# One-core spectral tower: a mode-major layout of the weights for the mode products, and its copies shared out anew between ScalarE, VectorE and GpSimd

## The edit

The weight tile in `ws` changes from output-major inside a block of 8 modes, where the 128 moving columns of a mode lie 8 elements apart, to mode-major, where they are adjacent. ScalarE copies the weights. VectorE copies the data and both parts of the exchanged copy. GpSimd keeps only the clearing of the constant zero part. The waits for the two semaphores that fall away are dropped.

```diff
--- before.py
+++ after.py
@@ -340,8 +340,6 @@
         w_in = [sem(f"w_in{i}") for i in range(2)]
         x1_in = [sem(f"x1_in{i}") for i in range(2)]
         x0_laid = sem("x0_laid")
-        x1_laid = sem("x1_laid")
-        x2_laid = sem("x2_laid")
         w_laid = sem("w_laid")
         added_up = sem("added_up")
         sums_chain = sem("sums_chain")
@@ -367,11 +365,6 @@
 
             return mix_base(l)[g % 3] + (g % 3 == 0) + g // 3 + 1
 
-        def lay(tile, half):
-
-            return tile.rearrange("p (n m) -> p n m", m=MODES)[:, :, half * 32:(half + 1) * 32]\
-                .rearrange("p n (h m) -> p h n m", m=8)
-
         def lay_x(tile, half):
 
             return tile.rearrange("p (b m) -> p m b", m=MODES)[:, half * 32:(half + 1) * 32]
@@ -380,9 +373,13 @@
 
             return tile.rearrange("p (m h b) -> p h m b", h=2, b=B)[:, h]
 
+        def lay_w(tile, half):
+
+            return tile.rearrange("p (o m) -> p m o", m=MODES)[:, half * 32:(half + 1) * 32]
+
         def laid_w(tile, which):
 
-            return tile.rearrange("p (k u o m) -> p k u o m", k=4, u=2, o=C)[:, :, which]
+            return tile.rearrange("p (m u o) -> p u m o", u=2, o=C)[:, which]
 
         def pass_base(l):
             return [b + m for b, m in zip(mix_base(l), MIX_USES)]
@@ -646,7 +643,7 @@
                 for c in range(CH):
                     if c + 2 < CH:
 
-                        for laid in (x0_laid, x1_laid, x2_laid, w_laid):
+                        for laid in (x0_laid, w_laid):
                             sp.wait_ge(laid, l * HALVES + 2 * (c + 1))
                         load(c + 2)
                     store(c)
@@ -933,10 +930,10 @@
                     at = half % 2
                     if half < 2:
                         pe.wait_ge(pw_spread, 2 * l + half + 1)
-                    for laid in (x0_laid, x1_laid, x2_laid, w_laid):
+                    for laid in (x0_laid, w_laid):
                         pe.wait_ge(laid, l * HALVES + half + 1)
                     x = xs2[at].rearrange("p (k m n) -> p k m n", k=4, m=8)
-                    w = ws[at].rearrange("p (k n m) -> p k m n", k=4, m=8)
+                    w = ws[at].rearrange("p (k m n) -> p k m n", k=4, m=8)
                     for k in range(4):
                         g = 4 * half + k
                         slot = g % 3
@@ -1213,7 +1210,7 @@
                 def spread(at):
 
                     dve.wait_ge(pw_cleared, 2 * l + at + 1)
-                    src = pwm[0:C, 0:C].unsqueeze(1).unsqueeze(3).to_broadcast([C, 4, C, 8])
+                    src = pwm[0:C, 0:C].unsqueeze(1).to_broadcast([C, 32, C])
                     dve.tensor_scalar(laid_w(ws[at], 1)[0:C], src, 2.0, None, ALU.mult).then_inc(pw_spread, 1)
 
                 def staged(half):
@@ -1228,7 +1225,10 @@
                 def lay_x0(half):
 
                     staged(half)
-                    dve.tensor_copy(laid_x(xs2[half % 2], 0), lay_x(xst[half // 2 % 2], half % 2)).then_inc(x0_laid, 1)
+                    src = lay_x(xst[half // 2 % 2], half % 2)
+                    dve.tensor_copy(laid_x(xs2[half % 2], 0), src)
+                    dve.tensor_copy(laid_x(xs2[half % 2], 1)[C:P], src[0:C])
+                    dve.tensor_scalar(laid_x(xs2[half % 2], 1)[0:C], src[C:P], -1.0, None, ALU.mult).then_inc(x0_laid, 1)
 
                 def product(g):
 
@@ -1558,15 +1558,15 @@
             def run_mix(l):
                 act.wait_ge(arena_free, l + 1)
 
-                def lay_x1(half):
+                def lay_w0(half):
 
                     c = half // 2
                     if half % 2 == 0:
-                        act.wait_ge(x1_in[c % 2], 2 * 16 * (l * (CH // 2) + c // 2 + 1))
+                        act.wait_ge(w_in[c % 2], 16 * (l * (CH // 2) + c // 2 + 1))
                     if half >= 2:
                         g = 4 * (half - 2) + 3
                         act.wait_ge(filled[g % 3], block_fills(l, g))
-                    act.mul(laid_x(xs2[half % 2], 1)[0:C], lay_x(xst[c % 2], half % 2)[C:P], -1.0).then_inc(x1_laid, 1)
+                    act.copy(laid_w(ws[half % 2], 0), lay_w(wst[c % 2], half % 2)).then_inc(w_laid, 1)
 
                 def take_block(g):
 
@@ -1582,10 +1582,10 @@
                         act.wait_ge(added_up, l * BLOCKS // 2 + (g - 4) // 2 + 1)
                     act.activation(sqr[g % 4].rearrange("p (m o) -> p m o", m=8), v, ACT.Square).then_inc(m_taken, 1)
 
-                lay_x1(0)
+                lay_w0(0)
                 for half in range(HALVES):
                     if half + 1 < HALVES:
-                        lay_x1(half + 1)
+                        lay_w0(half + 1)
                     for g in range(max(4 * half - 1, 0), 4 * half + 3):
                         take_block(g)
                 take_block(BLOCKS - 1)
@@ -1660,20 +1660,6 @@
                 for at in range(2):
                     pool.memset(laid_w(ws[at], 1)[C:P], 0.0).then_inc(pw_cleared, 1)
                 pool.wait_ge(pw_cleared, 2 * (l + 1))
-                for half in range(HALVES):
-                    c = half // 2
-                    if half % 2 == 0:
-                        pool.wait_ge(w_in[c % 2], 16 * (l * (CH // 2) + c // 2 + 1))
-                    if half >= 2:
-                        g = 4 * (half - 2) + 3
-                        pool.wait_ge(filled[g % 3], block_fills(l, g))
-                    if half % 2 == 0:
-                        pool.wait_ge(x1_in[c % 2], 2 * 16 * (l * (CH // 2) + c // 2 + 1))
-                    pool.tensor_copy(laid_w(ws[half % 2], 0), lay(wst[c % 2], half % 2)).then_inc(w_laid, 1)
-                    pool.wait_ge(w_laid, l * HALVES + half + 1)
-                    pool.tensor_copy(laid_x(xs2[half % 2], 1)[C:P], lay_x(xst[c % 2], half % 2)[0:C])\
-                        .then_inc(x2_laid, 1)
-                    pool.wait_ge(x2_laid, l * HALVES + half + 1)
 
             for l in range(LAYERS):
                 run_mix(l)
```

## The computation

```python
def _spectral_conv(h, w1, w2):
    xf = jnp.fft.rfft2(h)
    top = jnp.einsum('bixy,ioxy->boxy', xf[:, :, :M1, :M2], w1)
    bot = jnp.einsum('bixy,ioxy->boxy', xf[:, :, -M1:, :M2], w2)
    ...
    return jnp.fft.irfft2(of, s=(h.shape[-2], h.shape[-1]))
for l in range(LAYERS):                      # 4 layers, h is 64 images x 64 channels x 64 x 64
    sc = _spectral_conv(h, w1r[l] + 1j * w1i[l], w2r[l] + 1j * w2i[l])
    pw = jnp.einsum('bihw,oi->bohw', h, pw_w[l]) + pw_b[l][None, :, None, None]
    y = sc + pw
    ...                                      # batch norm over (0, 2, 3), then gelu
```

## Baseline

| | |
|---|---|
| time, median of 3 (lowest, highest) | 5467.59 us (5449.31, 5468.35) |
| profiled execution: its own time, and its span | 5476.03 us, span 5474.2 us |
| mean granted TensorE clock | 0.933 |
| busy: PE, PEld, DVE, ACT, POOL | 5040.9, 3600.8, 2052.3, 1968.0, 527.6 us |
| first and last mode product | 266.1, 4222.1 us |
| one chunk's `wst` load (2048 KB), issue to landing, median | 19.0 us |
| one half of a chunk's `xst` load (1024 KB), issue to landing, median | 12.5 us |
| `wst<-w_modes`, `xst<-a_d`, `m_d<-mo`: DMA issues | 32 of 2048 KB, 64 of 1024 KB, 64 of 1024 KB |
| L1578 ACT copy, L1583 ACT square, L1580 ACT copy, one | 0.574, 0.599, 0.210 us |
| L1243 DVE product, one | 0.69 us |

### Its profile

How to read it: one execution, slowest core, us unless ns; L and a number is a source line. 1 busy time by engine, 2 the same in 40 slices (tenths; PEclk the granted TensorE clock), 3 DMA queues, 4 the chain that set the end, 5 groups by cost and what they waited for, 6 DMA issues and landing times.

```text
span 5474.2 us, 128479 instructions
## 1 busy us (share of the span) xinstructions
PE 5040.9 (92%) x51573; PEld 3600.8 (66%) x51573; DVE 2052.3 (37%) x2953; ACT 1968.0 (36%) x2017; POOL 527.6 (10%) x172
## 2 busy tenths in 40 slices
PE   4799999999799899999699999999699999997877
PEld 2277677777577677777577677777577555554853
DVE  2033333333223444444333333333233333333547
ACT  0254232333244233333254333333254555554320
POOL 0143000000044000000143000000143000000000
PEclk6599899999899999999799999999799999998778
DMA  4664476667663788878754788888763333333320
GB/s 89 172 173 132 126 161 140 157 161 160 160 197 124 200 234 234 231 231 232 185 173 132 212 231 231 233 232 232 195 173 131 110 116 113 110 115 69 72 53 8
DMA packets 751612, 881.23 MB, mean 161 GB/s; under 512 B 391395, under 2 KB 592355, under 8 KB 742731
## 3 DMA queue, kind: packets, MB, share of 16 engines
q1 hardware_dynamic: 751499, 879.63, 59.0%
HBM read 428.67 MB, written 348.05 MB: 142 GB/s over the span
## 4 chain that ended last, share of the span: by engine, by line
PE 86%; DVE 3%; DMA 3%; SPq 3%; issue 2%; ACT 1%; POOL 0%; POOLq 0%; DVEq 0%; ACTq 0%
PE ps L945 18%; PE ps L739 12%; PE ps L807 10%; PE ps L801 7%; PE ps L840 7%; PE ps L822 7%; PE ps L828 6%; PE ps L777 5%; PE ps L847 4%; PE ps L795 3%; PE ps L927 2%; PE ps L855 2%; SPq L609 2%; DMA wst<-w_modes 1%; PE ps L1014 1%
## 5 line engine op out<-in xcount | busy, mean ns | idle before, releaser
L945 PE MATMUL ps<-ws,xs 128*128 128x128 f32 x4096 | 986.1, 414 | 90.7 <-POOL xs L1674 90.7
L945 PEld LDWEIGHTS ps<-ws,xs 128*128 128x128 f32 x4096 | 839.9, 209 | 284.4 <-issue 191.9
L1522 ACT ACTIVATE hh<-ps,mom 128x1024 f32<-128x1024 f32 x512 | 596.2, 1202 | 550.0 <-PE ps L807 550.0
L807 PEld LDWEIGHTS ps<-con,gt 64*128 64x128 f32 x8192 | 509.3, 191 | 417.3 <-issue 390.1
L1132 DVE COPY d<-ps 128x512 f32<-128x512 f32 x392 | 268.9, 686 | 1109.9 <-PE ps L828 854.6
L1505 ACT COPY d<-ps 128x1024 f32<-128x1024 f32 x98 | 185.9, 1897 | 1295.0 <-PE ps L840 1295.0
L807 PE MATMUL ps<-con,gt 64*128 64x128 f32 x8192 | 609.0, 289 | 0.0
L828 PEld LDWEIGHTS ps<-ht 128*64 128x64 f32 x12288 | 424.9, 138 | 221.7 <-issue 221.7
L840 PE MATMUL ps<-con,d1t 128*128 128x64 f32 x3136 | 387.5, 284 | 89.5 <-DMA d1t<-d 89.1
L840 PEld LDWEIGHTS ps<-con,d1t 128*128 128x128 f32 x3136 | 373.8, 199 | 98.1 <-issue 91.1
L828 PE MATMUL ps<-ht 128*64 128x64 f32 x12288 | 423.9, 222 | 0.0
(11 more groups left out here) (183 smaller groups left out, 5184.0 us busy)
## 6 DMA issues: line engine op xcount, KB each, us to landing
h_d<-hh SPq DMA_DIRECT2D x384, 512.0 KB, 6.3
hp<-h_d SPq DMA_DIRECT2D x384, 512.0 KB, 4.8
d1t<-d SPq DMA_DIRECT2D x1568, 64.0 KB
xst<-a_d SPq DMA_DIRECT2D x64, 1024.0 KB, 12.5
wst<-w_modes SPq DMA_DIRECT2D x32, 2048.0 KB, 19.0
m_d<-mo SPq DMA_DIRECT2D x64, 1024.0 KB, 5.8
mt<-m_d SPq DMA_DIRECT2D x128, 512.0 KB, 4.9
a_d<-d SPq DMA_DIRECT2D x384, 128.0 KB, 3.5
```

The source lines that it names most:

```text
L807: mm = pe.matmul(o[:, t * 512 + i * P:t * 512 + (i + 1) * P], gt[r, (4 * k + i) * P:(4 * k + i + 1) * P], ew_m[r, :], start=False, stop=(i ...
L945: mm = pe.matmul(ps[slot][:, m * P:(m + 1) * P], x[:, k, m], w[:, k, m], start=True, stop=True)
L1522: act.activation(hh[:, cols], o[:, :], ACT.Gelu, bias=shift_v, scale=scale_v).then_inc(freed[slot], 1)
```

## On the chip

Run time went down by 4.0%.

| | before | after |
|---|---|---|
| time, median (lowest to highest) | 5467.59 us (5449.31 to 5468.35) | 5241.59 us (5231.17 to 5249.72) |
| profiled execution, span | 5474.2 us | 5239.7 us |
| first to last mode product, four stages | 273.9, 273.8, 273.8, 273.9 us | 223.3, 220.1, 217.9, 222.2 us |
| mean granted TensorE clock | 0.933 | 0.911 |

The ratio is 0.9596 (95% interval 0.9555 to 0.9636): 226 us faster. Of the 234.5 us between the two spans, 1095.4 - 883.5 = 212 us lie between the first and the last mode product of the four stages; the other 22 us lie outside the stages' products, 20 of them before or between the stages. A round is four blocks, 64 rounds in all, so the mean round fell from 17.1 to 883.5 / 64 = 13.8 us.

A forecast was written before the change was run, and what follows sets the result against it. TensorE sets the pace in the mode-product stages; the change uncovers VectorE, whose product the sums await. 64 x (17.3 - 11.5) = 371 us, plus some 2 us a stage, less 30 us: 5467 - 340 = 5127 us, range 5045 to 5230.

The forecast's parts named there:

- A record of the product falls from 0.241 to 0.124 us: In the four mode-product stages, a TensorE record falls from 0.241 to 0.124 us, so two blocks take 4.0 us.
- The step from 64 columns to 128: The mode product was priced at the 0.124 us of L840, an f32 product with half the columns but the same load.
- The round is set by VectorE's product behind three laid tiles: In each round the next sums wait for VectorE's product after three tiles, 6.4 us; the round takes about 11.5 us.
- first term of the round: VectorE lays three strided tiles at 1.9 us each with GpSimd idle, then 0.7 us for its product: 6.4 us.
- The reserve of 0.5 us a round: About 0.5 us a round, 30 us in all, given back from the forecast gain for contention.
- second term of the round: After VectorE's product, TensorE's sums take 1.0 us and two blocks 4.0 us in each round.
- its way to end slower: New stalls drop TensorE's clock to 0.5: record 0.248 us, round nearly 20 us, kernel about 5635 us; slower at 0.02.
- The loads stay hidden: Loads need 19 us, get about 29 us of three shorter rounds and should mostly stay hidden, though asking for 270 GB/s.
- ScalarE stays below: In each round ScalarE, 4.4 us for laying and 5.1 us for its blocks, stays below the round's about 11.5 us.
- a shorter start of the four stages: At the start of the four mode-product stages, some 2 us a stage is gained.

## Review

### Why the direction was right and the time 115 us too low

**Main cause of the gain.** The 128 weight columns of a mode, read by TensorE as the moving operand, lay 32 bytes apart and are now adjacent. The busy time of the mode products fell from 986.1 to 569.5 us. With this layout alone, on top of the kernel before, the kernel took 5075.2 us against 5463.5 us; with the new shares of the copies alone it took 5439.7 us and the products again 986.1 us. So the gain is the layout's. The new shares are worth 24 us by themselves, all outside the products, and together with the layout they cost: the changed kernel is 5241.6 - 5075.2 = 166 us slower than the layout alone.

**A record of the product falls from 0.241 to 0.124 us (forecast).** Right where the clock is up: 32 records in 3.84 us are 0.120 us each. Over the whole kernel the mean was 569.5 / 4096 = 0.139 us; the rest is the lower clock, told below. The step from 64 columns to 128, which the forecast took to cost nothing beside the same weight load, did cost nothing: in the changed kernel the records of the mode product and those of the product with 64 columns have the same median duration, 275 ns. The page "SBUF — State Buffer" of the Trainium skill, in its section "Door 1: The DMA port swizzle", says that SBUF is read in lines of 16 bytes and that accesses that each cross to a new line pay a penalty. At 32 bytes apart every f32 element was on a new line. The runs agree, with 0.241 us a record at 32 bytes apart and 0.120 us adjacent; no run tried another distance.

**The round is set by VectorE's product behind three laid tiles (forecast).** The mechanism is right: TensorE's sums wait for a product that VectorE computes only after it has laid its tiles. With that product put ahead of the laying on VectorE, and the copy and square of its block ahead on ScalarE, no work removed, the kernel fell from 5241.6 to 5023.4 us and a steady round from 14.4 to about 10.6 us.

**Step that failed, first term of the round: three tiles at 1.90 us each, "where GpSimd is out of the way".** GpSimd was idle and the tiles of the round from 1537.37 us took 2.48, 2.28 and 1.88 us, 6.7 us and not 5.7. The slow 2.57 us of before were put down to the wrong neighbour. The first two tiles ran beside ScalarE's copy, which reads with the same step of 256 bytes; the third ran after it and was not slow. In all six traces each tile over 2.1 us ran beside such a copy of ScalarE, and the tiles without one took 1.86 to 2.08 us. The trace of before had such a case without GpSimd, whose first copy of the stage began at 259.9 us (timeline, start us, us):

```profile
254.34 2.36 DVE L1231 COPY xs<-xst 128x2048 f32<-128x2048 f32 x1 [9.60 <-DMA xst<-a_d]
254.40 7.68 ACT L1569 ACTIVATE xs<-xst 64x2048 f32<-64x2048 f32 x2 [19.55 <-DMA xst<-a_d]
```

The 1.90 us that the forecast took as its price came from the next tile, at 258.43 us. It too ran beside a copy of ScalarE and was fast all the same; why is open. The term was 1.0 us a round too small, and 53 of the 64 rounds had the two slow tiles. The reserve of 0.5 us a round took up about half of it.

**Step that failed, second term of the round: "then sums 1.0 and two blocks 4.0".** This priced the work behind the stand at full clock. With a stand of 2.9 us in each round the granted clock fell to 0.5 once a round, and sums and blocks took 1.9 + 4.6 us in the round from 1537.37 us, 1.6 us more than at full clock, and up to 7.7 us together in others. The mean clock between a stage's first and last product was 0.86. With that stand filled by products that nobody reads, the mean was 0.98 or 0.99, sums and blocks took 1.0 + 3.84 us and the kernel 5158.5 us, 83 us less, although TensorE did more. This is the larger part of the miss of 115 us. The forecast had named the clock as its way to end slower, but priced only a permanent fall (5635 us), not one in each round. The page "TensorE: Matmul & The Clock Gate" of the Trainium skill, in Part 1, says that the throttled state is the default and activity releases it; the trace agrees: behind the stand that ended at 1544.97 us the clock was 0.53 and then 0.64 in two windows of 2 us with TensorE busy, and 1.00 from 1549.0 us on.

**The loads stay hidden (forecast).** Right: with 11.1 us a round, the layout alone moved the same data faster than the changed kernel; in the changed kernel a load held the laying for 2.8 us in one early round of the second stage and not at all in its later ones.

**ScalarE stays below (forecast).** Right in the changed kernel, by a small margin. Its copy took 4.7 us, not 4.4, and its copy and square of the block were ready 5.7 us into the round, 1.0 us ahead of VectorE. In the kernel with the layout alone, where VectorE lays one tile, ScalarE is the one that holds the product.

**Sum.** The forecast's terms add up to 371 us for the rounds, 8 for a shorter start of the four stages and 30 given back: 371 + 8 - 30 = 349 us, or 5118 us. It wrote 340 and 5127, as if the 8 us were not there; that slip is small beside the miss. A round was put at 5.7 + 0.7 + 1.0 + 4.0 + 0.1 = 11.5 us. Measured, in the round from 1537.37 to 1551.51 us, it was 6.7 for the tiles, 0.8 to the sums, 1.9 for them and 4.7 for the two blocks: 14.1 us. From first to last product the four stages gained 212 us where the forecast had 341, and outside them the profiled run gained 22 us where it had 8. So the miss lies in the rounds, in the two terms above, and a gain outside the rounds that was not forecast made it smaller.

### What to carry to other kernels

When a bottleneck engine is made faster, look next at what stands in program order ahead of the instruction that frees its buffer: here 6.7 us of copies stood ahead of a 0.7 us product, and the order alone was worth 218 us. Price what follows a stand of TensorE at the clock that the stand leaves behind: one of 1.5 us in each round left it at 1.00 here, one of 2.9 us brought 0.5 in each round; no run tried a stand between them. And when an operand is made contiguous for one engine, count what the copy that lays it out now costs another: ScalarE's went from 1.9 to 4.7 us.

### What the runs showed of the hardware that was not expected

- Copies of VectorE and of ScalarE that both read with a step of 256 bytes can slow each other. Begun within 0.1 us of each other in the changed kernel they took 2.5 and 4.7 us. With VectorE's copy begun some 0.8 to 0.9 us after ScalarE's, fully overlapped with it, they took 1.96 and 3.81 us, about what each takes nearly alone (1.90 and 3.7 us at the start of a stage). The distance of the starts does not decide it alone: in the second pair of each stage of the kernel before, VectorE began 0.01 to 0.03 us ahead of ScalarE, and they took 1.90 and 3.6 us. What does decide it was not tried.
- ScalarE's copy of 128x2048 f32 took 1.91 us where it reads the tile in rows of 8 adjacent elements (old layout), and at least 3.69 us where each read is 256 bytes from the last. GpSimd's copy of the same tile went from 4.2 to 6.0 us, medians, with the same change of layout, which changes the order of its writes too.
- Extra TensorE work, three products of 512 columns a round that nobody reads, put into a stand of 2.9 us, made the kernel 83 us faster.
